# Graph attention on one core: ScalarE's side work moved later in its order, a block's row ends spread over two heads and two engines

**Profile.** The page is one execution under the profiler, slowest core; times in us unless marked ns, Lnnn a source line. Parts: engine busy times, 40 slices in busy tenths (PEclk is TensorE's granted clock), DMA queues, the critical chain, the costliest instruction groups (busy, mean ns, idle before and its releaser), DMA issues. The chain is left out here.

```text
span 2531.2 us, 87246 instructions
## 1 busy us (share of the span) xinstructions
PE 2425.5 (96%) x39896; PEld 2279.5 (90%) x39896; DVE 2298.7 (91%) x2225; ACT 2175.5 (86%) x2611; POOL 2.9 (0%) x18
## 2 busy tenths in 40 slices
PE   5899899999999999999999999999999999999996
PEld 2444499999999999999999989999999999999996
DVE  5676789999999999999999999999999999999997
ACT  1288899999988999988999889999889999899995
POOL 0000000000000000000000000000000000000000
PEclk9999899999999999999999999999999999999998
DMA  6678764544755546755546565456564455332210
GB/s 190 206 224 267 245 245 144 196 172 165 282 185 188 184 144 217 246 193 188 174 160 233 204 230 183 144 186 234 190 232 168 162 199 194 135 133 80 101 61 35
DMA packets 261058, 463.16 MB, mean 183 GB/s; under 512 B 14664, under 2 KB 186696, under 8 KB 242248
## 3 DMA queue, kind: packets, MB, share of 16 engines
q1 hardware_dynamic: 260688, 457.55, 52.8%
HBM read 387.71 MB, written 69.80 MB: 181 GB/s over the span
## 5 line engine op out<-in xcount | busy, mean ns | idle before, releaser
L1095 PE MATMUL ps<-shared 128*128 128x130 f16 x36864 | 2136.1, 220 | 49.0 <-DVE z L788 27.2
L1095 PEld LDWEIGHTS ps<-shared 128*128 128x128 fp8e4 x36864 | 2111.5, 98 | 56.7 <-issue 56.7
L477 ACT ACTIVATE shared<-z,n 128x1024 int8<-128x1024 f32 x864 | 915.3, 1137 | 12.6 <-PE ps L1095 10.5
L477 ACT ACTIVATE shared<-s1b,n 128x1024 int8<-128x1024 f32 x864 | 916.4, 1138 | 6.7 <-PE ps L1095 6.6
L744 DVE TENSOR_TENSOR shared<-shared,adjt 128x2048 int32<-128x2048 int32 x288 | 658.4, 2286 | 106.5 <-ACT shared L477 106.0
L752 DVE TENSOR_TENSOR shared<-shared,adjt 128x2048 int32<-128x2048 int32 x288 | 657.6, 2283 | 0.0
L732 DVE TENSOR_SCALAR shared<-s1b,sc 128x1024 int8<-128x1024 f32 x288 | 202.8, 746 | 4.5 <-PE ps L1095 4.5
L732 DVE TENSOR_SCALAR shared<-z,sc 128x1024 int8<-128x1024 f32 x288 | 202.8, 746 | 0.0
L640 DVE TENSOR_SCALAR adj_f<-adj_in 128x2048 uint8<-128x2048 int32 x144 | 175.6, 1220 | 14.5 <-PE ps L1004 13.9
L1068 PE MATMUL ps<-shared 128*128 128x512 f32 x384 | 168.8, 596 | 0.0
L473 ACT CAST z<-ps 128x512 int32<-128x512 f32 x120 | 69.3, 577 | 109.9 <-PE ps L1004 109.9
(11 more groups left out here) (104 smaller groups left out, 637.2 us busy)
## 6 DMA issues: line engine op xcount, KB each, us to landing
shared<-v_scratch SPq DMA_DIRECT2D x144, 1040.0 KB, 8.5
adj_in<-in_adj_dram SPq DMA_DIRECT2D x144, 1024.0 KB, 6.8
adjt_scratch<-z SPq DMA_DIRECT2D x120, 256.0 KB, 6.9
adjt<-adjt_scratch SPq DMA_DIRECT2D x30, 1024.0 KB, 9.0
v_scratch<-z SPq DMA_DIRECT2D x12, 1040.0 KB, 6.2
z<-in_x_dram SPq DMA_DIRECT2D x48, 256.0 KB, 2.8
s1b<-negs_scratch SPq DMA_DIRECT2D x24, 512.0 KB, 6.5
z<-negs_scratch SPq DMA_DIRECT2D x24, 512.0 KB, 6.7
```

Of the source, the lines that this page charges most:

```text
L477: return act.activation(cmp_i8[s % 3][:, c * IB:(c + 1) * IB], s1b[n % 2], ACT.Sign, bias=n2[:, h, s * SEG + c:s * SEG + c + 1])
L1095: return pe.matmul(ps[:, r // PER_BANK, at:at + REG], m[:, c * IB + t * P:c * IB + (t + 1) * P], V[hp][:, s * SEG + c, sg], start=first, s ...
```

**Starting point.**

| what | value |
|---|---|
| median of 3 runs | 2535.68 us (2534.48 to 2536.32) |
| the profiled execution | 2533.09 us, span 2531.2 us, mean granted clock 0.989 |
| busy: TensorE / VectorE / ScalarE | 2425.5 / 2298.7 / 2175.5 us (96 / 91 / 86%) |
| matmul of a segment, L1095 | 36864, 2136.1 us busy |
| comparison on ScalarE, L477, one tile | 1.14 us (six in a row take 6.34 us) |
| take_positive L744, take_negative L752 | 2.29 and 2.28 us |
| two comparisons on VectorE, L732 | 0.75 us each |
| cast of a unit, L640; join, L788 | 1.22 and 0.76 us |
| negative part, L559 and L561; unit taken out, L473 | 0.63 us each; 0.58 us |

**Task.**

```python
def reference(x, adj, L0_gnn_W, L0_gnn_a1, L0_gnn_a2):
    h = jnp.einsum('ni,hif->hnf', x, W)                    # x: 6144 x 512, W: 8 x 512 x 64
    s1 = jnp.einsum('hnf,hf->hn', h, a1)
    s2 = jnp.einsum('hnf,hf->hn', h, a2)
    scores = jax.nn.leaky_relu(s1[:, :, None] + s2[:, None, :], negative_slope=0.2)
    scores = jnp.where(adj[None] > 0, scores, -9e15)
    att = jax.nn.softmax(scores, axis=-1)
    out = jnp.einsum('hnm,hmf->hnf', att, h)
    out = jnp.transpose(out, (1, 0, 2)).reshape(6144, 512)
    return _layernorm(x + jax.nn.elu(out), axis=-1)
```

**Modification.** ScalarE takes an adjacency unit out in the middle of an odd segment instead of after an even one, makes a head's negative part in the middle of segment 5 of the next head instead of after its segment 3, and a block's root in the middle of segment 4 of head 1 instead of after its segment 0. It also normalises four of a block's eight row tiles, after segment 5 of head 1. VectorE divides at segment 3 instead of 2 and adds the ELU at segment 5 instead of 4. It makes the statistics in three parts (segment 5 of head 0, segments 0 and 2 of head 1) instead of two (segments 4 and 5 of head 0), and normalises the other four tiles at segments 4 and 5 of head 1 instead of all eight at segments 1 and 2. The rows are stored from segment 5 of head 1 instead of segment 3. The end of the last block is as it was.

```diff
 HALVES = (slice(0, 4), slice(4, 8))
 LAST_ACT = ((0, 1, 2, 3), (4, 5))
 LAST_DVE = ((), (6, 7))
+
+ROWS_ACT = (0, 1, 2, 3)
+ROWS_DVE = (4, 5, 6, 7)
 
 MADE = 3
 
...
                         reload(b + 1, s)
                     if h == 0 and b > 0 and s == 0:
                         reload(b, NSEG - 1)
-                    if h == 1 and b > 0 and s == 3:
+                    if h == 1 and b > 0 and s == NSEG - 1:
                         for t in range(IBT):
-                            sp.wait_ge(y_normed, (b - 1) * IBT + t + 1)
+                            if t in ROWS_ACT:
+                                sp.wait_ge(y_normed_act, (b - 1) * len(ROWS_ACT) + ROWS_ACT.index(t) + 1)
+                            else:
+                                sp.wait_ge(y_normed, (b - 1) * len(ROWS_DVE) + ROWS_DVE.index(t) + 1)
                             sp.dma_start(out_r[(b - 1) * IBT + t], y[:, t]).then_inc(out_stored, 16)
                         sp.wait_ge(out_stored, b * IBT * 16)
                         load_y(b)
-            by_act = by_dve = 0
+            by_act, by_dve = (NB - 1) * len(ROWS_ACT), (NB - 1) * len(ROWS_DVE)
             for k in range(2):
                 for t in range(HALVES[k].start, HALVES[k].stop):
                     if t in LAST_ACT[k]:
...
                 act.wait_ge(y_aggr, b * IBT + tiles.stop)
                 act.activation(std[:, tiles], mvs[:, tiles, 1], ACT.Sqrt, bias=epsc[:, 0:1]).then_inc(y_std, 1)
 
-            def normalise(part, tiles):
-                act.wait_ge(y_shift, part + 1)
+            def normalise(b, part, tiles):
+                act.wait_ge(y_shift, b + part + 1)
                 for t in tiles:
                     act.activation(y[:, t, :], y[:, t, :], ACT.Identity, bias=shift[:, t:t + 1],
                                    scale=rstd[:, t:t + 1]).then_inc(y_normed_act, 1)
...
                         if q >= 3:
                             act.wait_ge(seg_used, q - 2)
                         for c in ACT_TILES:
+                            m = UPH * n - 1 + s // 2
+                            if s % 2 and c == 2 and 0 <= m < (NB - 1) * UNITS:
+                                evac_unit(UNITS + m)
                             if s == 1 and n and c == 4:
                                 low_parts(n - 1, 0)
+                            if s == NSEG - 1 and n and c == 3:
+                                negative_part(n - 1)
+                            if h == 1 and b and s == 4 and c == 3:
+                                root(b - 1)
                             i = compare(n, s, c)
                         i.then_inc(cmp_act, 1)
                     if s == 1 and n:
                         low_parts(n - 1, 1)
-                    if s == 3 and n:
-                        negative_part(n - 1)
-                    if h == 1 and s == 0 and b:
-                        root(b - 1)
-                    m = UPH * n - 1 + s // 2
-                    if s % 2 == 0 and 0 <= m < (NB - 1) * UNITS:
-                        evac_unit(UNITS + m)
+                    if h == 1 and b and s == NSEG - 1:
+                        normalise(b - 1, 0, ROWS_ACT)
...
-            def normalise(b, tiles):
-                if tiles[0] == 0:
-                    dve.wait_ge(y_std, b + 1)
-                    dve.reciprocal(rstd[:, :], std[:, :]).then_inc(y_rstd, 1)
-                    dve.wait_ge(y_rstd, b + 1)
+            def shifts(b, part=0, t0=0, t1=IBT):
+                dve.wait_ge(y_std, b + part + 1)
+                dve.reciprocal(rstd[:, t0:t1], std[:, t0:t1]).then_inc(y_rstd, 1)
+                dve.wait_ge(y_rstd, b + part + 1)
+                dve.scalar_tensor_tensor(shift[:, t0:t1], mvs[:, t0:t1, 0], -1.0, rstd[:, t0:t1], ALU.mult, ALU.mult
+                                         ).then_inc(y_shift, 1)
+
+            def normalise(tiles):
                 for t in tiles:
                     dve.tensor_scalar(y[:, t, :], y[:, t, :], mvs[:, t, 0:1], rstd[:, t:t + 1],
                                       ALU.subtract, ALU.mult).then_inc(y_normed, 1)
...
                     if n:
                         if s == 1:
                             weigh(n - 1)
+                        if h == 2 and s == 3:
+                            add_elu(n - 2)
+                        if s == 3:
+                            divide(n - 1)
+                        if s == NSEG - 1 and h != 1:
+                            add_elu(n - 1)
+                        if s == NSEG - 1 and n == NHEADS - 1:
+                            judge_early()
+                    if h == 0 and b and s == NSEG - 1:
+                        statistics(b - 1, range(0, 2))
+                    if h == 1 and b:
+                        if s == 0:
+                            statistics(b - 1, range(2, 5))
                         if s == 2:
-                            divide(n - 1)
-                        if s == 4 and h != 1:
-                            add_elu(n - 1)
-                        if s == 5 and n == NHEADS - 1:
-                            judge_early()
-                        if h == 2 and s == 0:
-                            add_elu(n - 2)
-                    if h == 0 and b:
+                            statistics(b - 1, range(5, IBT))
+                        if s == 3:
+                            shifts(b - 1)
                         if s == 4:
-                            statistics(b - 1, range(0, 2))
+                            normalise(ROWS_DVE[0:2])
                         if s == 5:
-                            statistics(b - 1, range(2, IBT))
-                    if h == 1 and b:
-                        if s == 1:
-                            normalise(b - 1, range(0, 3))
-                        if s == 2:
-                            normalise(b - 1, range(3, IBT))
+                            normalise(ROWS_DVE[2:4])
...
```

More of the change, by code:

```diff
@@ L428, in _ @@
                         by_dve += 1
-                        sp.wait_ge(y_normed, NT - IBT + by_dve)
+                        sp.wait_ge(y_normed, by_dve)
                     sp.dma_start(out_r[NT - IBT + t], y[:, t]).then_inc(out_stored, 16)
@@ L604, in _ @@
                 root(NB - 1, k, HALVES[k])
-                normalise(k, LAST_ACT[k])
+                normalise(NB - 1, k, LAST_ACT[k])
             def path():
@@ L890, in _ @@
             n = NHEADS - 1
             cut = [HALVES[k].start for k in range(2)] + [IBT]
[L893 to L902, removed]
@@ L920, in _ @@
             add_elu(n, 1, cut[1], cut[2])
-            shifts(0)
+            shifts(NB - 1, 0, cut[0], cut[1])
+            normalise(LAST_DVE[0])
             statistics(NB - 1, range(cut[1], cut[2]), 1)
             judge()
-            shifts(1)
+            shifts(NB - 1, 1, cut[1], cut[2])
+            normalise(LAST_DVE[1])
             dve.wait_ge(bad_reduced, 1)
```

**Outcome.** Change in run time: +0.63%.

The changed kernel takes 2551.87 us (median of 4 runs, 2546.97 to 2554.16) against 2535.08 us (2534.33 to 2536.32): 16.8 us slower, ratio 1.0063, 95% interval 1.0046 to 1.0081. The profiled execution took 2554.16 us with a span of 2552.3 us, against a span of 2531.2 us.

What follows compares the result with a forecast made beforehand. TensorE was taken as the bound; block changes would lose 41 to 48 us against 41 before, plain heads up to 4 us more, giving 2541 us, slightly slower, range 2522 to 2556 (faster 0.30, same 0.28, slower 0.42).

Steps and rivals of the forecast that it cites:

- The join before head 1 is late by 3.3 us: At a block change, VectorE's two statistics batches ahead of this join, about 3.5 us more than a plain head, delay it 3.3 us.
- The join before head 2 is late by 3.9 us: At a block change, ScalarE's 26.5 us plus VectorE's 7.6 us against TensorE's four segments of 30.2 us: 3.9 us late.
- 7.2 us of waits a block: At each block change, TensorE's waits for the two late joins, before heads 1 and 2, were put at 7.2 us together.
- 1.4 us of slow clock after each: At each block change, 1.4 us of slow clock after each late join, giving 8.6 to 10 us with the waits.
- the predicted sum: Over the five block changes, 41 to 48 us lost after the change, against 41 us before.
- The last block, without casts, loses less: At the last block's change, which has no casts, the loss was put about 2 us below the others' 8.6 to 10.
- TensorE waits for nothing in a plain head: In plain heads TensorE has no waits, so removing ScalarE's stalls does not help; the join's margin is only about 0.1 us.
- 41 us are the most that can come back: Five block changes lose about 8 to 9 us each, counted against 816 matmuls a window; 41 us is the most recoverable.
- The loss of up to 4 us in plain heads: Across all plain heads, the change was forecast to lose up to 4 us, beside the block changes.
- The strongest way to the other side: At block changes, full clock and a hidden second join leave about 4 us lost per block: 2516 us; faster overall 0.30.

**Why the kernel became slower, and where the prediction held.**

The main cause: at each block change TensorE now waits long for two joins instead of one, and each wait is followed by a segment of matmuls at a lower clock. At the first change the join before head 1 keeps TensorE idle for 3.95 us (4.11 us before, with another 1.41 us one segment earlier) and the join before head 2 for 3.57 us (1.09 us before). The segments behind the two take 9.10 us each; before, the one behind the first join took 10.02 us and the one behind the second 7.50 us, the normal time. From head 0 to head 3 this change takes 147.11 us instead of 144.63. The first join is late because VectorE makes two batches of statistics ahead of it, five rows where it was eight before: with one of them moved behind the join the wait fell to 1.97 us and the kernel took 2532.51 us. The three rows fewer gained only 0.16 us there, as the negative part now holds up the same chain: with that moved behind the comparisons of segment 5 the wait was 2.77 us. The second join is late because ScalarE does the root, two table loads, a unit, a negative part and four rows in the two segments ahead of the comparisons on which it hangs. Shrinking only the four rows to one column took that wait to 1.77 us, its segment back to 7.49 us, and the kernel to 2536.31 us, the time of before.

Point by point, as the prediction put it:

- *Slightly slower, 2541 us, 2522 to 2556.* Slower it is, 2551.87 us: by 16.8 us and not by about 6. The direction and the two late joins were right, the size was too small.
- *The join before head 1 is late by 3.3 us because two batches of statistics lie ahead of it.* Measured 3.95 us. The prediction gave the join a margin of 0.1 us in a plain head, where the changed kernel has a wait of 0.44 us; that is most of the difference (an estimate from the two waits). With one batch moved behind the join the wait fell to 1.97 us.
- *The join before head 2 is late by 3.9 us because ScalarE has 26.5 us of work where TensorE has four segments of 30.2 us.* Measured 3.48 to 3.57 us in the four changes with casts. At the first change 26.2 us pass from ScalarE's first comparison for segment 4 to the mask that VectorE makes from its comparisons for head 2 (739.35 to 765.57 us). The prediction assumed 1.28 us for the change to a table of another function, from the root's load in the trace of before. The trace after has 1.28 us for each of the two loads, with its own ACTIVATE 0.01 to 0.02 us behind it and another ACTIVATE directly ahead of it. The Trainium skill (ScalarE: Activation LUTs, section What ACT_TABLE_LOAD costs) states about 1283 ns for the load and another 1380 ns of drain for each switch. The load agrees with the trace; no drain of that size stands beside it there, so the measurement decides for 1.28 us.
- *7.2 us of waits a block plus 1.4 us of slow clock after each.* This is the term that was mis-sized: at the first change the waits sum to 8.1 us (3.95, 0.60 and 3.57; the 0.60 us at segment 5 of head 1 was not in the sum), and the slow segments cost 1.6 us each, up to 2.5 us at the third and fourth changes (9.99 and 10.01 us). That is 11 to 12 us per change with casts, where 8.6 to 10 us were predicted against 8 to 9 before. The five changes together lost about 13 us more than before, and the predicted sum had 0 to 7 us for them.
- *The last block, without casts, loses less.* It does: its waits are 3.13, 0.91 and 2.35 us, and the stretch takes 1.7 us more than before.
- *TensorE waits for nothing in a plain head, with 0.1 us of margin at the join, and 41 us are the most that can come back.* Here the reading of the trace failed. The gap of 0.15 us that the trace of before puts down to "issue" ahead of a head is no free margin but a wait for the join: TensorE starts 0.26 us behind the join's end there, as it does where the trace names the join. With the negative part moved behind the comparisons of segment 5 a plain head took 44.90 us, against 45.35 before and 45.50 in the changed kernel, and a window of 45 us held 822 matmuls instead of 811 to 816. So the 816 that were taken as TensorE's full pace were not, and the limit of 41 us was set too low. The loss of up to 4 us in plain heads, on the other hand, came as forecast: 0.15 us in each of some 26.
- *The strongest way to the other side: shorter waits leave the clock up and the second join is hidden.* It did not happen in this change, where both waits were followed by slow segments. With shorter waits the clock did mostly stay up: with the four rows shrunk, the segment behind a second wait of 1.77 to 1.80 us took 7.49 us at all four changes with casts, and with one batch of statistics moved, the one behind a first wait of 1.97 to 2.00 us at three of the four (9.10 us at the other).

ScalarE's waits that the change removes were real (its 5.10 us at the root are gone, and it no longer waits for the units), but at the first change of the kernel before VectorE worked without a pause up to the join before head 1 (718.84 us), so ScalarE was not what TensorE waited for there. Whether ScalarE's waits had a part in the 1.09 us before head 2, no run shows. Now it waits 189.2 us in all for TensorE before it can make comparisons.

The change could have been a gain: moving one of its own parts is enough to turn it. The negative part in the middle of segment 5 holds back the last comparisons by 1.2 us, and VectorE has no pause from there through masks, ELU addition, masks and cast to the join. With that one call moved behind the three comparisons that follow it, the changed kernel took 2519.53 us, 0.67% less than before (ratio 0.9933, 0.9916 to 0.9950), though TensorE still waits 4.24 us before head 2. What the spread of the row ends costs or brings by itself stays open: with the rest of the change put back to the old order the kernel took 2540.95 us, but with a third wait of up to 2.53 us a change that came from the place of one ELU addition in that run.

Of the 21.1 us between the two profiled spans 5.2 us lie ahead of the first attention matmul. They belong to the run and not to the change: in four variants of the changed kernel with the same start that matmul came between 303.05 and 308.50 us, and in the kernel before at 303.40 us.

**What to carry to other kernels.**

Side work that is taken out of an engine's stall can still be harmful if it is put between the instructions that a downstream chain waits for: follow the chain from the result that the busiest engine waits for back to the last instruction that feeds it, and put side work behind that one, not ahead of it. A repeated small gap of the bounding engine, even one put down to "issue", is worth a look at what ended just before it: here such gaps hid a chain that arrived late, and a head became 0.45 us shorter than before once the chain arrived earlier. Two waits cost more than one of the same sum if each is followed by a stretch at the lower clock: in the four changes with casts the slow segments cost 1.4 to 2.8 us a change before and 3.2 to 4.1 us after.

**What the runs showed of the hardware.**

Where TensorE had waited 3.48 to 4.25 us at a change with casts, the next segment took 8.73 to 10.30 us instead of 7.5. In the changed kernel the mean granted clock of two such segments is 0.81. That is no level of its own: in the first of them the clock is 0.50 (1.2 GHz) from 723.5 to 726.0 us and 1.00 (2.4 GHz) from 726.5 us. The Trainium skill (TensorE: Matmul & The Clock Gate, section What's actually happening) gives 1.2 GHz for the throttled state and 2.4 GHz for the released one; the 0.50 and 1.00 of this trace agree with it. The length of the wait alone did not decide. With only the row ends spread, the segment behind a wait of 2.41 us took 7.49 us at the first change, and the one behind 2.40 us took 8.93 us at the fourth. With the negative part moved, the segment behind a wait of 2.77 us took 7.49 us at the first change and 8.71 us at the second. With one batch of statistics moved, the segment behind a wait of 1.97 us took 7.49 us at the first change and 9.10 us at the second.
